# Weighted segment sums: who weighs the rows, who builds the selection tiles, who issues the loads

## The edit

GpSimd leaves the sums. VectorE weighs the values and chooses tiles 2 and 3 of the four. ScalarE makes tiles 0 and 1 from distances: the key's negative plus the group's first node, then the absolute value of count plus that, then relu(1 - distance). SyncE issues the loads of values and of weights. SyncE and VectorE fetch the numbers of two groups at a time, for which the number of groups is rounded up to an even one (452).

```diff
@@ -93,7 +93,7 @@
     IN_GROUPS = COLS // TILES
     FULL = TAIL // TILES
     GROUPS = -(-((P * COLS + WINDOWS * (P - 1)) // P) // TILES)
-    SUMS = (P * COLS + WINDOWS * (GROUP - 1)) // GROUP
+    SUMS = -(-((P * COLS + WINDOWS * (GROUP - 1)) // GROUP) // 2) * 2
     NPOS = GROUPS * GROUP
     TILES_MAX = NPOS // P
     SPARE_TILES = WINDOWS + TILES
@@ -597,10 +597,12 @@
     def windows_of(engine, window, i):
 
         of_group = window[:, bass.ds(i, 1), :].rearrange("a g j -> a (g j)")
-        _, numbers = nc.values_load_multi_w_load_instructions(
-            of_group, engines=[mybir.EngineType.PE], min_val=0, max_val=WINDOWS - 1,
-            skip_runtime_bounds_check_because="a count of WINDOWS - 1 comparisons")
-        return numbers
+        return several(mybir.EngineType.PE, of_group, WINDOWS - 1, "a count of WINDOWS - 1 comparisons")
+
+    def several(engine, numbers, most, reason):
+
+        return nc.values_load_multi_w_load_instructions(
+            numbers, engines=[engine], min_val=0, max_val=most, skip_runtime_bounds_check_because=reason)[1]
 
 
     PARTS = 48
@@ -1236,30 +1238,44 @@
     def weighted_sums(total, value_rows, weight_rows, width, heads, key, n):
 
         PICKS = 4
-
-        def start_of(engine, i):
-            tile = engine.value_load(sum_start[n][:, bass.ds(i, 1)], min_val=0, max_val=TILES_MAX)
-            return tile * P
+        BY_ACT = TILES // 2
+        assert WIDE % 2 == 0
 
         with ExitStack() as st:
             value = sb(st, [P, WIDE, TILES, D])
             weight = sb(st, [P, WIDE, TILES * width])
             pick = sb(st, [P, PICKS, TILES, P])
+            minus_key = sb(st, [P, BANKS, BY_ACT])
+            distance = sb(st, [P, BANKS, BY_ACT, P])
             ps_sum = [ps(st, [P, 512]) for _ in range(BANKS)]
             loaded = [sem(f"loaded{s}") for s in range(WIDE)]
             weights_loaded = [sem(f"weights_loaded{s}") for s in range(WIDE)]
             weighted = sem("weighted")
             pick_ready = sem("pick_ready")
+            key_ready = sem("key_ready")
+            distance_ready = sem("distance_ready")
+            act_pick_ready = sem("act_pick_ready")
             summed = sem("summed")
             added = sem("added")
             cleared = sem("cleared")
+
+            def columns(slot):
+                return weight[:, slot, :].rearrange("p (j c) -> p j c", j=TILES)
+
             with nc.Block() as block:
 
                 @block.sync
                 def _(sp):
+                    tiles = [None, None]
+
                     def load(i, slot, turn):
-                        first = start_of(sp, i)
+                        if slot % 2 == 0:
+                            tiles[:] = several(mybir.EngineType.SP, sum_start[n][:, bass.ds(i, 2)], TILES_MAX,
+                                               "the smaller of a start and TILES_MAX")
+                        first = tiles[slot % 2] * P
                         wait(sp, summed, i - WIDE + 1)
+                        sp.dma_start(weight[:, slot, :], weight_rows[bass.ds(first, GROUP), :].rearrange(
+                            "(p j) c -> p (j c)", j=TILES)).then_inc(weights_loaded[slot], 16)
                         sp.dma_start(value[:, slot, :, :], value_rows[bass.ds(first, GROUP), :].rearrange(
                             "(p j) c -> p j c", j=TILES)).then_inc(loaded[slot], 16)
 
@@ -1267,55 +1283,70 @@
 
                 @block.scalar
                 def _(act):
-                    def load_weights(i, slot, turn):
-                        first = start_of(act, i)
-                        wait(act, summed, i - WIDE + 1)
-                        act.dma_start(weight[:, slot, :], weight_rows[bass.ds(first, GROUP), :].rearrange(
-                            "(p j) c -> p (j c)", j=TILES)).then_inc(weights_loaded[slot], 16)
-
-                    pipelined(act, SUMS, [load_weights], WIDE)
-
-                @block.gpsimd
-                def _(pool):
-                    def weigh(i, slot, turn):
-                        pool.wait_ge(loaded[slot], 16 * (turn + 1))
-                        pool.wait_ge(weights_loaded[slot], 16 * (turn + 1))
-                        by_head = value[:, slot, :, :].rearrange("p j (h d) -> p j h d", h=heads)
-                        pool.tensor_tensor(by_head, by_head,
-                                           weight[:, slot, :].rearrange("p (j c) -> p j c", j=TILES)[:, :, 0:heads].unsqueeze(3)
-                                           .to_broadcast([P, TILES, heads, D // heads]), ALU.mult).then_inc(weighted, 1)
-
-                    pipelined(pool, SUMS, [weigh], WIDE)
+                    a = nc.scalar
+
+                    def key_of_pick(i, slot, turn):
+                        act.wait_ge(weights_loaded[slot], 16 * (turn + 1))
+                        wait(act, distance_ready, i - BANKS + 1)
+                        a.activation(minus_key[:, slot % BANKS, :], columns(slot)[:, 0:BY_ACT, key], ACT.Identity,
+                                     bias=sum_first[n][:, bass.ds(i, 1)], scale=-1.0).then_inc(key_ready, 1)
+
+                    def measure(i, slot, turn):
+                        act.wait_ge(key_ready, i + 1)
+                        wait(act, act_pick_ready, i - BANKS + 1)
+                        for j in range(BY_ACT):
+                            last = a.activation(distance[:, slot % BANKS, j, :], count1[:, :], ACT.Abs,
+                                                bias=minus_key[:, slot % BANKS, j:j + 1])
+                        last.then_inc(distance_ready, 1)
+
+                    def choose(i, slot, turn):
+                        act.wait_ge(distance_ready, i + 1)
+                        wait(act, summed, i - PICKS + 1)
+                        a.activation(pick[:, slot % PICKS, 0:BY_ACT, :], distance[:, slot % BANKS, :, :], ACT.Relu,
+                                     bias=ones[:, 0:1], scale=-1.0).then_inc(act_pick_ready, 1)
+
+                    pipelined(act, SUMS, [key_of_pick, measure, choose], WIDE)
 
                 @block.vector
                 def _(dve):
                     v = nc.vector
                     v.memset(total[:, :, :], 0.0).then_inc(cleared, 1)
                     dve.wait_ge(cleared, 1)
+                    windows = [None, None]
 
                     def choose(i, slot, turn):
                         dve.wait_ge(weights_loaded[slot], 16 * (turn + 1))
                         wait(dve, summed, i - PICKS + 1)
-                        v.scalar_tensor_tensor(pick[:, slot % PICKS, :, :],
-                                               weight[:, slot, :].rearrange("p (j c) -> p j c", j=TILES)[:, :, key:key + 1]
-                                               .to_broadcast([P, TILES, P]), sum_first[n][:, bass.ds(i, 1)],
-                                               count1[:, :].unsqueeze(1).to_broadcast([P, TILES, P]), ALU.subtract,
+                        v.scalar_tensor_tensor(pick[:, slot % PICKS, BY_ACT:TILES, :],
+                                               columns(slot)[:, BY_ACT:TILES, key:key + 1]
+                                               .to_broadcast([P, TILES - BY_ACT, P]), sum_first[n][:, bass.ds(i, 1)],
+                                               count1[:, :].unsqueeze(1).to_broadcast([P, TILES - BY_ACT, P]), ALU.subtract,
                                                ALU.is_equal).then_inc(pick_ready, 1)
 
+                    def weigh(i, slot, turn):
+                        dve.wait_ge(loaded[slot], 16 * (turn + 1))
+                        by_head = value[:, slot, :, :].rearrange("p j (h d) -> p j h d", h=heads)
+                        v.tensor_tensor(by_head, by_head,
+                                        columns(slot)[:, :, 0:heads].unsqueeze(3)
+                                        .to_broadcast([P, TILES, heads, D // heads]), ALU.mult).then_inc(weighted, 1)
+
                     def add(i, slot, turn):
-                        w = window_of(dve, sum_window[n], i)
+                        if slot % 2 == 0:
+                            windows[:] = several(mybir.EngineType.DVE, sum_window[n][:, bass.ds(i, 2)], WINDOWS - 1,
+                                                 "a count of WINDOWS - 1 comparisons")
                         dve.wait_ge(summed, i + 1)
                         wait(dve, added, i)
-                        here = total[:, bass.ds(w, 1), :].rearrange("p a d -> p (a d)")
+                        here = total[:, bass.ds(windows[slot % 2], 1), :].rearrange("p a d -> p (a d)")
                         v.tensor_tensor(here, here, ps_sum[slot % BANKS][:, 0:D], ALU.add).then_inc(added, 1)
 
-                    pipelined(dve, SUMS, [choose, None, add], WIDE)
+                    pipelined(dve, SUMS, [choose, weigh, None, add], WIDE)
 
                 @block.tensor
                 def _(pe):
                     def add_up(i, slot, turn):
                         pe.wait_ge(weighted, i + 1)
```

(1 more changed line is left out.)

## The computation

```python
# layer 0: scores -> softmax weights a per edge and head, then
v_e = ((x @ Wv)[dst] + edges @ Wev).reshape(-1, HE, HD)
agg = jax.ops.segment_sum(a[:, :, None] * v_e, src, num_segments=n)
...
out = (self_c - agg).reshape(n, HE * HD)
return out @ Wout + bout
...
# layer 1: w is the softmax weight per edge, relation and head
msg = (src_feat * w[..., None]).reshape(E, H * D)
out = jax.ops.segment_sum(msg, dst, num_segments=N)
...
# both
h = jnp.maximum(_layernorm(x, axis=-1), 0.0)
x = x + layer(h, ...)
```

## Where the time went without the edit

| What | Value |
| --- | --- |
| median of 3 executions | 9911.25 us (9910.06 to 9911.7) |
| profiled execution, its own time | 9912.99 us |
| its span in the trace | 9911.3 us |
| busy share of the span | PE 81%, DVE 70%, POOL 64%, ACT 33% |
| L1284 POOL, weighing, x902 | 1232.9 us, 1390 ns each |
| L1299 DVE, choosing, x902 | 1212.2 us, 1344 ns each |
| L1321 PE, summing, x7216 | 1026.2 us busy |
| first summing stretch | about 5288 to 5945 us |
| second summing stretch | about 9225 to 9890 us |

### One profiled run, no edit

How to read it: one execution, slowest core, us unless ns; L and a number is a source line. 1 busy time by engine, 2 the same in 40 slices (tenths; PEclk the granted TensorE clock), 3 DMA queues, 4 the chain that set the end, 5 groups by cost and what they waited for, 6 DMA issues and landing times. The chain is left out here.

```text
span 9911.3 us, 254100 instructions
## 1 busy us (share of the span) xinstructions
PE 8044.1 (81%) x66809; PEld 7050.4 (71%) x66810; DVE 6935.5 (70%) x12639; ACT 3278.0 (33%) x10728; POOL 6391.1 (64%) x5980
## 2 busy tenths in 40 slices
PE   6999999999979999999505777988888885883577
PEld 4669999999878888888504663877777775552565
DVE  9989999998845555555497996433333332998899
ACT  0137777777723333333130002222222221222000
POOL 1237777777777777777448990677777777000787
PEclk8889999999989999999758995999999998555899
DMA  6843333333378888888606770222222221442677
GB/s 190 250 122 102 102 103 105 105 105 105 105 194 220 220 219 219 220 220 219 184 15 198 201 193 4 54 58 58 58 58 59 58 58 48 23 23 36 177 189 182
DMA packets 2207406, 1253.61 MB, mean 126 GB/s; under 512 B 1125526, under 2 KB 2014699, under 8 KB 2205904
## 3 DMA queue, kind: packets, MB, share of 16 engines
q1 hardware_dynamic: 1191266, 532.29, 21.0%
q0 software_dynamic: 212416, 558.32, 18.4%
q10 hardware_dynamic: 803630, 161.82, 8.1%
HBM read 745.07 MB, written 510.05 MB: 127 GB/s over the span
## 5 line engine op out<-in xcount | busy, mean ns | idle before, releaser
L1538 POOL DMA_INDIRECT by_dst<-sb x1660 | 1680.9, 1013 | 784.7 <-issue 505.4
L693 POOL DMA_INDIRECT by_src<-sb x1612 | 1608.1, 998 | 552.2 <-issue 469.7
L911 POOL DMA_INDIRECT sb<-kv_table,sb x1660 | 1569.6, 946 | 522.3 <-issue 469.6
L1564 PE MATMUL ps<-sb 128*128 x13280 | 1601.3, 279 | 364.3 <-ACT sb L1586 363.7
L1564 PEld LDWEIGHTS ps<-sb 128*128 128x128 f32 x13280 | 1526.2, 190 | 453.5 <-issue 453.5
L1321 PE MATMUL ps<-sb 128*128 128x128 f32 x7216 | 1026.2, 286 | 564.5 <-DVE sb L1299 270.5
L1321 PEld LDWEIGHTS ps<-sb 128*128 128x128 f32 x7216 | 877.2, 192 | 713.2 <-issue 308.1
L1284 POOL TENSOR_TENSOR sb<-sb 128x512 f32<-128x512 f32 x902 | 1232.9, 1390 | 152.2 <-DMA sb<-by_dst 106.3
L788 PE MATMUL ps<-sb 128*128 128x49 f32 (+1 forms) x6448 | 1264.6, 311 | 0.0
L1299 DVE SCALAR_TENSOR_TENSOR sb<-sb 128x512 f32<-128x512 f32 x902 | 1212.2, 1344 | 0.1
L972 DVE TENSOR_TENSOR sb<-sb,ps 128x1024 f32<-128x1024 f32 x415 | 506.8, 1221 | 998.9 <-DMA sb<-kv_table,sb 982.2
(11 more groups left out here) (230 smaller groups left out, 16022.2 us busy)
## 6 DMA issues: line engine op xcount, KB each, us to landing
sb<-values SPq DMA_DIRECT2D x451, 256.0 KB, 3.1
sb<-by_dst SPq DMA_DIRECT2D x451, 256.0 KB, 3.5
by_src<-sb POOLq DMA_DIRECT2D x83, 1360.0 KB
sb<-by_src SPq DMA_DIRECT2D x415, 272.0 KB
values<-sb ACTq DMA_DIRECT2D x415, 256.0 KB
sb<-in_edge_attr SPq DMA_DIRECT2D x381, 256.0 KB
sb<-kv_table,sb POOLq DMA_INDIRECT x1660
by_dst<-sb POOLq DMA_INDIRECT x1660
```

Source lines behind the costliest of these rows:

```text
L693: pool.indirect_dma_start(by_src[:, :], bass.IndirectOffsetOnAxis(ap=index[:, slot, j:j + 1], axis=0), rows[:, slot, j, :], None, bounds_c ...
L911: pool.indirect_dma_start(kv[:, slot, j, :], None, kv_table[:, :], bass.IndirectOffsetOnAxis(ap=target[:, slot, j:j + 1], axis=0)).then_in ...
L1538: pool.indirect_dma_start(by_dst[:, :], bass.IndirectOffsetOnAxis(ap=index[:, slot, j:j + 1], axis=0), rows[:, slot, j, :], None, bounds_c ...
L1564: last = nc.tensor.matmul(ps_feat[slot % 2][:, j, 0:FEAT], pick[:, slot % 2, t, j * P:(j + 1) * P], features[:, bass.ds(w[j], 1), t, :].re ...
```

## On the chip

The edit cost 1.0% of the run time.

The changed kernel takes 10014.67 us (median, 10013.42 to 10015.33) against 9910.83 us: 1.0104 times as long, 95% interval 1.0091 to 1.0116. It is 104 us slower, where 190 us less were forecast.

The account below looks back on a forecast made before the run. VectorE was taken to set the pace at 1.46 us a round; after the change all engines and transfers nearly level, 1.25 us a round, 0.21 us less, over 902 rounds 190 us: 9720 us, between 9650 and 9820 us.

Parts of the forecast that it names:

- The engines' share of the sum: Compute engines, per round after the change: VectorE 1.14 us, TensorE 1.13 us, ScalarE 1.25 us or less with overlap; nearly level.
- The forecast gain of 0.21 us a round: Both stretches: a round forecast at 1.25 us instead of 1.46 us, over 902 rounds 190 us.
- GpSimd as the reason for the dear choice: VectorE's choice takes 1.344 us, another 128x512 operation 0.687 us; GpSimd working beside it is taken as the reason.
- The transfers: DMA engines: a share of 0.78 of 1.46 us, so 1.14 us a round, near 90% busy after the change.
- SyncE: the step that failed: SyncE issuing both loads: 0.88 us together, fitting 1.25 us if a fetch of two addresses takes at most about 0.7 us.
- read the second stretch of the kernel before as VectorE's alone: Second stretch before the change: 1.46 us a round, VectorE busy for all of it and setting the pace.
- The rival named for the slow side: SyncE: fetch 0.9 us, two addresses twice that, so 1.8 us a round, about 300 us lost, 10215 us; slower: chance 0.05.

## Looking back

### Why the prediction was wrong

**The main cause.** The change gave SyncE the weights' loads on top of the values' loads. SyncE then needs 1.45 us a round (one group of 512 edges) in the first stretch and 1.70 us in the second, and sets the pace in both. The old pace was 1.46 us in the first stretch, set by VectorE, and 1.47 us in the second, so the first stretch stood still by chance and the second lost 0.23 us on 452 rounds, the measured 104 us. With only the loads and their fetches moved and the compute left as it was, the kernel took 10016.67 us, as long as with the whole change (10014.67 us). With the fetch of addresses taken from SyncE, whose loads then take other rows, it took 9778.81 us, with one in every round instead of every second 10233.18 us.

**The engines' share of the sum: nearly right.** The forecast put VectorE at 1.14 us a round, TensorE at 1.13 us and ScalarE at up to 1.25 us. With the fetch of addresses taken from SyncE, the first stretch ran at 1.19 us, with VectorE busy for 200 of 200 us, ScalarE for 199 and TensorE for 193. The limits were level, as forecast. Two sizes were too low: in the changed kernel the choice of two tiles took 0.484 us, not 0.41 us, and ScalarE's recorded durations add up to 0.294 + 2 x 0.386 + 0.492 = 1.56 us, not 1.25 us; its operations overlap enough to fit into 1.19 us. The forecast gain of 0.21 us a round was there to be had in that stretch, and a little more: 1.46 - 1.19 = 0.27 us. In the second, SyncE held the round at 1.43 us even without the fetch.

**GpSimd as the reason for the dear choice: right, as far as the traces show.** The forecast took GpSimd's work beside it for the reason that VectorE's choice of four tiles took 1.34 us. In the kernel before, the end of the first stretch has a choice beside GpSimd and two after its last multiplication (timeline: start, duration, engine, line):

```profile
5942.95 2.96 POOL L1284 TENSOR_TENSOR sb<-sb 128x512 f32<-128x512 f32 x2
...
5945.12 1.34 DVE L1299 SCALAR_TENSOR_TENSOR sb<-sb 128x512 f32<-128x512 f32 x1
...
5946.58 0.74 DVE L1299 SCALAR_TENSOR_TENSOR sb<-sb 128x512 f32<-128x512 f32 x1
...
5947.44 0.74 DVE L1299 SCALAR_TENSOR_TENSOR sb<-sb 128x512 f32<-128x512 f32 x1
```

GpSimd ends at 5945.91 us, and the same operation falls from 1.34 to 0.74 us. Full use of VectorE is not the reason: with only the loads and their fetches moved, VectorE was busy for 177 of 200 us in the second stretch, and the choices there still grew with GpSimd's part in them, from a median of 1.13 us where its work overlapped them for 0.5 to 0.6 us to 1.36 us for 0.8 to 0.9 us. The Trainium skill ("SBUF — State Buffer", section "Who interferes with whom") says that a VectorE instruction with two SBUF inputs contends with a GpSimd instruction that reads SBUF; these rows agree: 1.34 us beside GpSimd, 0.74 us without it.

**The transfers: not the limit.** The forecast gave them 1.14 us a round at full use. Both loads in one queue moved 247 GB/s at a DMA share of 0.84 in the first stretch when SyncE had no fetch to do, so the changed kernel's 202 GB/s was not the queue's end.

**SyncE: the step that failed.** The forecast added 0.88 us for two issues and said that this fits 1.25 us if a fetch of two addresses takes at most about 0.7 us. The fetch takes only 0.475 us for two rounds, and it did not fit. The two terms were nearly right: issues 0.93 us and fetch 0.24 us a round. What was left out is everything between them: register arithmetic, moves and the look at the semaphore leave gaps of 0.19 to 0.26 us at each issue, and 0.39 us more beside the fetch. In two rounds that is about 1.0 us, so 0.5 us a round: 0.93 + 0.24 + 0.51 = 1.68 us.

The forecast also read the second stretch of the kernel before as VectorE's alone, and the trace of that kernel shows otherwise. SyncE never waited for a free slot there, and five of its issues in a row took 6.34 us (timeline: start, duration, queue, line):

```profile
9399.98 6.34 SPq L1263 DMA_DIRECT2D sb<-by_dst  x5
```

That is (6.34 - 0.54) / 4 = 1.45 us from issue to issue, of which 0.54 us is the issue and 0.9 us the fetch and the work around it. GpSimd waited for these loads (between 9250 and 9880 us; us in total, times, longest):

```profile
POOL sb L1284 <- DMA sb<-by_dst: 79.5, 226, 1.2
```

So SyncE was level with the full VectorE there before it got a second load, and a round of 1.25 us needed a shorter sequence on SyncE even without the second load. In the first stretch it had a little to spare: 73.2 us of waits over about 430 rounds, 0.17 us a round.

**The rival named for the slow side was the right one, at the wrong price and chance.** It took all the 0.9 us that a round of before left SyncE beside its issue for the fetch, doubled that for two addresses, and came to 1.8 us a round and 10215 us, with a chance of 0.05. Measured were 1.45 and 1.70 us. The 0.9 us were right for the second stretch, but only 0.268 us of them are the fetch. Two addresses did not double them: the gap that holds the fetch of two takes 0.86 us once in two rounds, and the other gaps, which the rival put at nothing, 0.19 to 0.26 us each.

**Why the second stretch is the slower one.** The values of the first stretch lie in 2 KB runs, and SyncE's issue of them takes 0.333 us; those of the second are cut from wider rows into 512-byte runs, and their issue takes 0.550 us. With the weights at 0.360 against 0.333 us that is 0.24 us a round, which is the difference between 1.45 and 1.70 us. The bytes moved are no more than in the first.

**Both directions, once more.** With the weights issued by GpSimd and all compute as changed, the kernel took 9814.69 us, 96 us less than before the change. So the changed compute is a gain when SyncE does not have to issue both loads. The Trainium skill ("DMA: Bandwidth & Descriptors", section "Issuing engines are not separate DMA queues") says that issuing on several engines saves only the sequencer's time, "which is usually small relative to the DMA itself". The first half agrees with these runs. Small it was not here: SyncE's sequence was the limit with 1.70 us a round in the second stretch, and the DMA engines were busy for a share of 0.66 of it.

### What to carry to other kernels

Before a load moves to another engine's queue, add up that engine's sequence for a round as the trace has it, from issue to issue: the gaps between issues belong to the sum as much as the issues, and here they were 45% of it (1.50 of 3.36 us). Look, stage by stage, whether that queue ever waits for a free buffer: one that waits little has little slack, and one that never waits has none, even beside a compute engine that is busy all the time. Here the second stretch showed that before the change. When waits for a transfer show up on the engines that compute, ask first when the transfer was issued, and only then how fast it is.

### What the runs showed of the hardware that was not expected

- A fetch of one address on SyncE takes 0.268 us (kernel before, median of its rows), a fetch of two 0.475 us, so putting two into one fetch saves little of the load itself. In the kernel before, register work of 0.152 us and a bounds check of 0.018 us followed each fetch; the changed kernel leaves the check out.
- ScalarE took 0.386 us for an absolute value on 128x128 with a bias per partition, where an activation of that size took 0.310 us before, and 0.294 us for two columns.
- The recorded durations of VectorE stretch when it is full: with SyncE's fetch left out, the weighing of 128x512 reads 0.91 us in the first stretch (VectorE busy for 200 of 200 us) and 0.69 us in the second (179 of 200), at the same work. A sum of recorded durations, or a busy share below one, is therefore no floor for a round: at a busy share of 0.88 (176.21 of 200 us, 1.45 us a round in the changed kernel) VectorE could still go to 1.19 us.
